# Graph attention over a dense int32 adjacency: a new preface, another order of the half blocks, one unit less of lead, and transfers of 2 MB

## What was changed

The preface is written anew: the centring of x goes from VectorE to GpSimd, minus the mean to ScalarE; Wh carries -s, t, -t ahead of its 64 columns and a one behind them, so the sums of weights need no steps of their own; V's unscaled values Y lie in V itself; the first `edges` stands ahead of the products. Units go through half 0 of four blocks and then half 1 of the four, so that half of the products stands behind the first units. The transposes run one unit ahead of the multiplies, `edges` two. The output of the last body is stored by SyncE, not GpSimd. Adj comes in transfers of 2 MB with rows of 16 KB, one to a unit, into four places. The rows of the last steps share one tile.

```diff
-    TW = UW // 2
+    TW = UW
-    RT = 8
+    RT = 4
...
-            return k % 2, k % PU // 2
+            return k % KE, k // KE
...
+                sp.wait_ge(s_res, NI)
+                sp.dma_start(out_i[NI - 1], res[:, :, :].rearrange("p (w b) f -> p w b f", b=2)).then_inc(s_last, 16)
+                sp.wait_ge(s_last, 16)
...
+                    nc.gpsimd.tensor_tensor(xh[:, out_of(b)], xh[:, out_of(b)],
+                                            stat[:, 1, out_of(b)].unsqueeze(2).to_broadcast([P, RR, F]), ALU.add)\
+                        .then_inc(s_xc, 1)
...
                 def body(i, first=False, last=False):
                     for k in range(BU):
                         if not (last and k + 1 >= BU):
                             copy_unit(i, k + 1)
-                        if k == 1 and not first:
+                        if k == 0 and not first:
                             copy_lows(i - 1, 1)
-                        if k == 5:
+                        if k == 6:
                             copy_lows(i, 0)
+                        if first and k == 1:
+                            high_parts(2)
+                        if first and k == 2:
+                            high_parts(3)
                         if not (last and k + 3 >= BU):
                             step(i, k + 3)
-                        if k == 4 and not first:
+                        if k == 2 and not first:
                             negative_part(i - 1)
...
+                nc.vector.reciprocal(lim[:, 5:6], lim[:, 4:5]).then_inc(s_lim, 1)
+                edges(0, 0)
+
+                dve.wait_ge(s_lim, 3)
+                dve.wait_ge(s_u, 2)
                 products(0)
-                edges(0, 0)
+                edges(0, 1)
                 low_parts(0)
+                codes(0, 0)
                 products(1)
-                edges(0, 1)
+                edges(0, 2)
                 low_parts(1)
...
                 def body(i, first=False, last=False):
+                    lead = 3 if first else 2
                     for k in range(BU):
-                        if not (last and k + 2 >= BU):
-                            codes(i, k + 2)
+                        if not (last and k + 1 >= BU):
+                            codes(i, k + 1)
                         find_ups(i, k)
-                        if not (last and k + 3 >= BU):
-                            edges(i, k + 3)
-                        if k == 2 and not first:
+                        if k == 1 and not first:
                             take_sums(i - 1, 1)
                             divide(i - 1)
-                        if k == 5 and not first:
+                        if k == 4 and not first:
                             result(i - 1)
-                        if k == 6:
+                        if k == 7:
                             take_sums(i, 0)
+                        if k + lead < (BU if last else BU + 2):
+                            edges(i, k + lead)
+                        if first and k == 0:
+                            products(2)
+                        if first and k == 1:
+                            low_parts(2)
+                            products(3)
+                        if first and k == 2:
+                            low_parts(3)
...
                     for k in range(BU):
-                        if not (last and k + 2 >= BU):
-                            transpose_unit(i, k + 2)
-                        multiply_unit(i, k)
-
+                        if not (last and k + 1 >= BU):
+                            transpose_unit(i, k + 1)
+                        multiply_unit(i, k, first)
```

## What the kernel has to compute

```python
def reference(x, adj, W, a):
    h = jnp.maximum(_layernorm(x, axis=-1), 0.0)
    Wh = h @ W
    a1, a2 = a[:64, 0], a[64:, 0]
    e = leaky_relu((Wh @ a1)[:, None] + (Wh @ a2)[None, :], 0.2)
    scores = where(adj > 0, e, -9e15)
    h_prime = softmax(scores, axis=1) @ Wh
    return x + elu(h_prime)
```

## Where the time went without the edit

| | before |
|---|---|
| median of three runs | 724.67 us |
| profiled execution | 723.94 us, span 720.2 us |
| busy TensorE / VectorE / ScalarE | 638.5 / 625.0 / 633.3 us |
| queue of adj and x (q1) | 270.55 MB, 41024 packets, 91.1% of the span of 16 engines |
| chain that ended last | DMA 50%, VectorE 19%, ScalarE 11%, TensorE 9% |
| granted TensorE clock, mean | 0.964 |
| ScalarE, one sign step / one copy of a unit | 3727 / 1017 ns |

### Profiler output for the unedited kernel

The page is one execution under the profiler, slowest core; times in us unless marked ns, Lnnn a source line. Parts: engine busy times, 40 slices in busy tenths (PEclk is TensorE's granted clock), DMA queues, the critical chain, the costliest instruction groups (busy, mean ns, idle before and its releaser), DMA issues.

```text
span 720.2 us, 24610 instructions
## 1 busy us (share of the span) xinstructions
PE 638.5 (89%) x10422; PEld 627.6 (87%) x10422; DVE 625.0 (87%) x640; ACT 633.3 (88%) x361; POOL 36.1 (5%) x47
## 2 busy tenths in 40 slices
PE   5753999999899998999899898989899998999891
PEld 4533999999899898989899898989899898989891
DVE  7897899999898989989898989889898989889851
ACT  5587999999899897989899897989899897989840
POOL 1000000101000010101000010000000000000000
PEclk9985999999999999999999999999999999999996
DMA  9663999999999999999999999999999999999900
GB/s 319 274 244 129 400 423 420 421 419 423 418 422 420 422 418 422 420 422 423 420 421 419 422 419 421 420 422 420 420 422 420 422 418 422 419 422 421 411 26 9
DMA packets 42882, 275.02 MB, mean 382 GB/s; under 512 B 4976, under 2 KB 9072, under 8 KB 10096
## 3 DMA queue, kind: packets, MB, share of 16 engines
q1 hardware_dynamic: 41024, 270.55, 91.1%
q0 software_dynamic: 1536, 4.20, 1.6%
q10 hardware_dynamic: 304, 0.03, 0.0%
HBM read 272.66 MB, written 2.10 MB: 382 GB/s over the span
## 4 chain that ended last, share of the span: by engine, by line
DMA 50%; DVE 19%; ACT 11%; PE 9%; issue 7%; SPq 1%; DVEq 1%; ACTq 0%; POOL 0%
DMA adj_ring<-in_adj 50%; DVE code L432 10%; ACT work L331 8%; PE psum L684 3%; PE psum L682 3%; PE psum L667 2%; DVE code L439 2%; SPq L219 1%; DVE work L445 1%; ACT work L338 1%; ACT trow L305 1%; DVE V L531 1%; DVE lows L402 1%; DVE lows L411 1%; DVE Wh L421 1%
## 5 line engine op out<-in xcount | busy, mean ns | idle before, releaser
L684 PE MATMUL psum<-V,work 128*128 128x130 f16 x4096 | 498.8, 222 | 0.0
L682 PE MATMUL psum<-V,work 128*128 128x130 f16 x4096 | 498.6, 221 | 0.0
L331 ACT ACTIVATE work<-trow,ns 128x4096 int8<-128x4096 f32 x128 | 477.1, 3727 | 0.0
L682 PEld LDWEIGHTS psum<-V,work 128*128 128x128 fp8e4 x4096 | 405.0, 99 | 0.0
L684 PEld LDWEIGHTS psum<-V,work 128*128 128x128 fp8e4 x4096 | 400.9, 98 | 0.0
L432 DVE TENSOR_SCALAR code<-adj_ring 128x4096 uint8<-128x4096 int32 x128 | 294.1, 2298 | 41.9 <-DMA adj_ring<-in_adj 40.3
L667 PE MATMUL psum<-identb,code 128*128 128x128 bf16 x2048 | 139.9, 223 | 52.8 <-DVE code L439 45.4
L667 PEld LDWEIGHTS psum<-identb,code 128*128 128x128 bf16 x2048 | 122.9, 100 | 58.0 <-DVE code L439 45.4
L439 DVE SCALAR_TENSOR_TENSOR code<-work,code 128x1024 int32<-128x1024 int32 x128 | 156.8, 1225 | 15.0 <-ACT work L331 12.6
L338 ACT COPY work<-psum 128x1024 int32<-128x1024 int32 x128 | 130.2, 1017 | 39.2 <-PE psum L667 38.4
L445 DVE TENSOR_SCALAR work<-work 128x1024 int32<-128x1024 int32 x128 | 87.9, 686 | 3.2 <-PE psum L684 3.2
(11 more groups left out here) (77 smaller groups left out, 133.5 us busy)
## 6 DMA issues: line engine op xcount, KB each, us to landing
adj_ring<-in_adj SPq DMA_DIRECT2D x256, 1024.0 KB, 15.4
work<-in_x SPq DMA_DIRECT2D x4, 512.0 KB, 6.1
xg<-in_x POOLq DMA_DIRECT2D x16, 128.0 KB, 6.0
out_y<-res POOLq DMA_DIRECT2D x16, 128.0 KB, 5.9
W<-in_L_gnn_W ACTq DMA_DIRECT2D x2, 16.0 KB, 4.4
a_sb<-in_L_gnn_a ACTq DMA_DIRECT2D x1, 0.5 KB, 5.9
```

The costliest lines, as they stand in the source:

```text
L331: nc.scalar.activation(sign[:, k % 2].bitcast(I8), trow[:, h * UW:(h + 1) * UW], ACT.Sign, bias=ns[:, B:B + 1] if isinstance(B, int) else ...
L682: nc.tensor.matmul(sums_of[:, 0:FP], up8[:, j // 2, j % 2], V[:, jb, 0:FP], start=h == 0 and j == 0, stop=False, skip_group_check=True)
L684: last = nc.tensor.matmul(sums_of[:, FP:2 * FP], down8[:, j // 2, j % 2], V[:, jb, FP:2 * FP], start=False, stop=h == 1 and j == HB - 1, s ...
```

## Measured

The kernel now needs 3.6% less time.

The kernel now takes 698.46 us (median of four runs, 697.99 to 700.55) against 725.03 us: ratio 0.9638, 95% interval 0.961 to 0.9667. The profiled execution took 697.99 us, with a span of 696.2 us. The device time thus lies 1.8 us above the span, where before it lay 3.7 us above it (723.94 and 720.2).

The account below looks back on a forecast made before the run. The prediction took DMA time for adj, plus stretches where DMA stands still in preface and tail, as the bound: 724 - 17 (preface) - 7 (transfers) - 11 (tail) = about 689 us, 8 times in 10 between 678 and 701.

Parts of the forecast that it names:

- What bounds the kernel: Steady loop from 145 us: runs at the pace of the adj transfers, 421 GB/s, 4.98 us per unit of 2.10 MB.
- Transfers, 7 us forecast: Adj transfers: 16 KB rows would give about 430 GB/s; half of the possible 14 us counted, 0 to 14, likely 7.
- a fixed time for each packet: Adj queue: some 14 ns fixed per packet, estimated from the first window, where x in 512-byte rows shared the queues.
- ScalarE would cap the gain: Steady loop: ScalarE's 4.85 to 4.95 us per unit limits what faster transfers bring.
- Preface, 17 us forecast: Before the steady loop: earlier edges let DMA idle less; stalls of about 10 us stay, 14 to 20 us gained.
- The step that failed: Preface: edges(0) to (3) near 25, 29, 37 and 45 us, with half of the products moved behind edges(3).
- Tail, 11 us forecast: After DMA's end near 684 us: shorter lead, SyncE's store and less queueing in the ring gain 6 to 12 us.
- the lead between codes and multiply: Tail: one unit less between codes and multiply saves one unit on TensorE, about 4.6 us.
- the ring's last units: Tail: the last units in the ring queue less; no size of its own within the 6 to 12 us.
- The way to slower: Steady loop: shorter lead hides less work, 0.4 us more per unit, 51 us, about 740 us; slower given 0.02.

## Review

### Why the prediction held in its range, and where its largest step failed

The change brought 26 us, 725 to 698.5 us, and no single part of it carries the gain: three do, and together they make the whole. The kernel moves 275 MB; from 140 to 640 us the DMA is fully busy (share 1.01) both before and after, so time comes from its rate, from its standing still before that, and from what follows its end. The forecast was 689 us, 35 us gained: 17 in the preface, 7 by the transfers, 11 in the tail. Measured are about 7, 8 and 11. The time lies in the forecast range, in its upper part; that two of the three sizes fit so well is in part luck, as told below.

**What bounds the kernel: right.** The forecast took the adj transfers as the bound of the steady stretch. With transfers of 1 MB and rows of 8 KB put back, and nothing else, the rate fell from 427 to 421 GB/s and the kernel took 706.65 us instead of 698.46; the time follows the DMA.

**Transfers, 7 us forecast: the row's length is shown, the size came out partly by luck.** The forecast put the gain on a fixed time for each packet, here one row of a partition. 226.5 MB after 140 us take 530.5 us at 427 GB/s and 538 at 421, 7.5 us; putting the transfers back alone cost 8.2 us. That the row and not the transfer counts was shown by 256 transfers of 1 MB with rows of 16 KB: 427 GB/s, 699.23 us. That it is a fixed time for each packet, and not another effect of a longer row, is argued. The forecast had 14 ns per packet from a window that mixed in 512-byte rows; 16 KB take 613.9 ns at 427/16 GB/s per DMA engine and 622.7 at 421/16, which makes some 9 ns (an estimate from the two rates). The forecast then halved 14 us to 7 because ScalarE would cap the gain. No cap showed: the DMA share stayed at 1.01, with ScalarE busy for 475 of 500 us. So a fixed time taken too high and a cap that did not come made up for each other. The Trainium skill, page "DMA: Bandwidth & Descriptors", section "Where 436 GB/s comes from", gives 435 GB/s as the ceiling of the 16 ports; 427 agrees with it, being 98% of that.

**Preface, 17 us forecast: wrong, about 7 measured.** `edges`, VectorE's pass over the adj of a unit, hands the unit's place in the ring back to the DMA. The step that failed is the one that counted an `edges` of unit 3 near 45 us, with half of the products (the columns V) moved behind it, as time gained. The `edges` of units 0 to 3 came at 27.9, 32.6, 41.2 and 48.6 us, near the forecast 25, 29, 37 and 45. But the moved products then stood in the way of the units after: unit 5 came at 64.6 and unit 6 at 72.2 us. With all products put back ahead of the first body, unit 3 came at 60.2 us, 11.6 us later, but unit 6 only 2.4 us later, and the kernel took 701.75 us: the moving was worth 3.3 us. Against the kernel before, where unit 3 came at 67.2 and unit 6 at 80.9 us, unit 3 gained 18.6 us and unit 6 only 8.7; 6.2 of these 8.7 us were there with all products ahead too (unit 6 at 74.7 us), so they come from the other changes of the preface.

The 10 us between 17 and 7 fall into three parts of about 3 us each. First, the forecast counted 24 us of idle DMA and 10 that stay, which makes 14; for the rest of its "14 to 20", and so of its 17, it gave no source. Second, the stalls were larger: between 20 and 80 us the DMA idled 23% of the time, 13.8 us, against 41%, 24.6 us, before, and the lead in bytes at 80 us is worth 10.4 us. (From 20 to 70 us, the forecast's own window, the idle time is about 11.7 us.) Third, about 3.5 us of this are lost again before 140 us, by a cost that the forecast put at nothing.

This cost lies at the change of bodies. The first body runs `edges` three units ahead and the others two, so there one turn of the loop hands back no place of the ring: between 96 and 112 us the DMA share falls to 0.89 and the rate to 329 GB/s. With the lead of three kept until the last body the rate there is 429, and the DMA ends some 4 us sooner. Yet the time fell only to 697.37 us, 1 us less and within the noise, because TensorE, 100% busy from 660 to 680 us, then sets the end. From this it follows (argued, not run) that a preface which delivered the forecast 17 us would not have brought it whole either: the engines follow the DMA too closely.

**Tail, 11 us forecast: the lead right, the sum partly by luck.** The forecast priced two of its parts, 4.6 us for the lead and perhaps 1 for the store; the rest of the 11 it put on the ring's last units without a price. From the last `edges` to the last multiply it is 12.9 us instead of 17.1, 4.25 us. With `edges` three units ahead in the last body alone it was 17.5 us again and the kernel took 703.11 us, 4.65 us more. The forecast named the lead between codes and multiply; that one stayed short in this run, so the lead of `edges` is what counts.

From the last multiply to the end of the span it is 11.9 instead of 15.5 us, 3.6 us less, with the same small steps ahead of the store. Only about 0.5 us of that are gained up to the moment when the store's data have moved (about 711.7 us before, 690.8 after). Some 2.7 us are gained in the DMA's silence between those data and its last 33 KB, which begin at about 717.0 and 693.4 us. So up to its data the store brought less than the forecast 1 us, and the close of the program behind it, which the forecast did not count, brought more. A further 1.95 us lie outside the span. The last `edges` comes 16.15 us sooner than before; taking off the preface's 6.9 us and the transfers' 7.5, some 1.7 us are left, which lie between the DMA's end and that `edges`: before the change the last two `edges` stood behind the division of the body before and did not wait for data, while now the last one does, for 0.72 us.

**The way to slower: did not come.** By it each of the 128 units would have paid 0.4 us for the shorter lead; a rate of 427 GB/s at a share of 1.01 between 140 and 640 us leaves no room for such a wait.

What stays open: the 2.7 us at the close of the program, the 1.95 us outside the span, and which of the other changes of the preface gained the 6.2 us. Every recorded execution of the kernels with SyncE's last store lies 1.7 to 1.9 us above its span, and every one of the kernel before 3.7 to 4.1; the store alone was not tried, so that it is the cause is not shown.

### What to carry to other kernels

Work that is moved behind the first use of a buffer is gained only if the stretch that it is moved into has room; follow the schedule until the loop is steady, not just to the first place it frees. Where the loop ran at the DMA's pace, the shorter lead of `edges` cost nothing (427 GB/s with a lead of two and with one of three) and saved about one unit's time, 4.65 us, at the end; but the change of the lead between two loops cost a turn. Where a queue is always full, lengthen the contiguous row first: at 1 MB and at 2 MB per transfer with rows of 16 KB the rate was the same 427 GB/s, with rows of 8 KB it was 421.

### What the runs showed of the hardware that was not expected

Which partitions a transfer covers, and with them which rows of adj it reads, can halve the rate. With each unit in two transfers one after the other on one queue, of partitions 0 to 63 and 64 to 127, the DMA began at 216 to 228 GB/s at a share of 1.01, and the kernel took 1019.83 us, 856 in its fastest execution; with even and odd partitions, the same sizes and rows of the same length, it moved 427 GB/s and took 699.23 us. The Trainium skill, page "SBUF — State Buffer", section "Door 1: The DMA port swizzle (why `[64,N]` ≈ `[32,N]`)", says that partitions 0 to 63 reach only 8 of the 16 ports, about 218 GB/s, and 64 to 127 the other 8. The first quarter of that run agrees with it, at 216 to 228 GB/s; after that the rate lies above it.

The Trainium skill, page "SBUF — State Buffer", section "Can I just issue two DMAs to hit both halves?", says that only one transfer over all 128 partitions reaches all 16 ports. Here the measurement decides otherwise: transfers of 64 partitions each, even and odd in turn, moved the same 427 GB/s as transfers of all 128, and the lower and upper halves rose by themselves to 390 to 412 GB/s in the last quarter of the run. Why they rose was not tried.
